# Memory stage written out straight, with the work at the ends of its batches in another order

**Trace summary.** How to read it: one execution, slowest core, us unless ns; L and a number is a source line. 1 busy time by engine, 2 the same in 40 slices (tenths; PEclk the granted TensorE clock), 3 DMA queues, 4 the chain that set the end, 5 groups by cost and what they waited for, 6 DMA issues and landing times. The chain is left out here.

```text
span 1740.7 us, 29569 instructions
## 1 busy us (share of the span) xinstructions
PE 1534.3 (88%) x11206; PEld 1276.1 (73%) x11206; DVE 1020.5 (59%) x1500; ACT 707.9 (41%) x1261; POOL 196.1 (11%) x210
## 2 busy tenths in 40 slices
PE   5776779898979979977658999999999999998998
PEld 3454557686766768865547899999899999767997
DVE  5554456666887775544556555555556555336665
ACT  2343124454534444423133444544445444324443
POOL 3330003000069700000000000000000000000000
PEclk9998889999998989988878999999999999998999
DMA  5120153211020023310041010101100120023331
GB/s 166 50 58 0 49 178 135 94 40 75 35 107 2 1 89 106 95 35 1 0 143 60 9 63 36 37 36 72 38 37 36 62 69 2 7 67 118 116 106 53
DMA packets 27787, 108.12 MB, mean 62 GB/s; under 512 B 5670, under 2 KB 7846, under 8 KB 23142
## 3 DMA queue, kind: packets, MB, share of 16 engines
q1 hardware_dynamic: 24486, 98.24, 16.6%
q0 software_dynamic: 2624, 7.77, 1.5%
q10 hardware_dynamic: 560, 0.46, 0.1%
HBM read 106.00 MB, written 0.46 MB: 61 GB/s over the span
## 5 line engine op out<-in xcount | busy, mean ns | idle before, releaser
L1871 PE MATMUL psum<-a_r_hi,a_p_store 125*128 125x256 f32 x1344 | 259.9, 279 | 3.7 <-issue 3.0
L1871 PEld LDWEIGHTS psum<-a_r_hi,a_p_store 125*128 125x128 f32 x1344 | 215.9, 188 | 10.6 <-issue 3.6
L2019 ACT CAST a_p_store<-psum 125x512 fp32r<-125x512 f32 x168 | 98.5, 586 | 290.8 <-PE psum L1887 290.7
L2145 DVE TENSOR_TENSOR a_p_store<-psum,a_p_store 125x512 fp32r<-125x512 f32 x168 | 116.2, 691 | 163.5 <-ACT a_p_store L2019 163.5
L1871 PE MATMUL psum<-a_r_lo,a_p_store 125*128 125x256 f32 x672 | 186.4, 277 | 0.0
L1102 ACT ACTIVATE c_feat<-psum 125x512 f32<-125x512 f32 x192 | 99.2, 604 | 93.1 <-PE psum L1000 93.1
L1848 PE MATMUL psum<-a_t_hi,a_q_hi 128*128 128x500 f32 x336 | 131.7, 448 | 3.0 <-issue 3.0
L1213 DVE SCALAR_TENSOR_TENSOR c_w_all<-c_feat,c_mask_now,c_w_all 125x1024 f32<-125x1024 f32 x88 | 116.9, 1328 | 28.4 <-ACT c_feat L1102 26.2
L1871 PEld LDWEIGHTS psum<-a_r_lo,a_p_store 125*128 125x128 f32 x672 | 126.8, 189 | 6.2
L2123 DVE TENSOR_REDUCE a_neg_max<-psum 128x1 f32<-128x1500 f32 x56 | 96.4, 1721 | 30.1 <-DVE a_inv L2137 20.7
L1848 PE MATMUL psum<-a_t_lo,a_q_hi 128*128 128x500 f32 x336 | 104.7, 393 | 0.0
(11 more groups left out here) (344 smaller groups left out, 3595.2 us busy)
## 6 DMA issues: line engine op xcount, KB each, us to landing
m_w<-in_m_pack SPq DMA_DIRECT2D x64, 448.0 KB, 3.3
c_ctx_t<-in_ctx_t SPq DMA_DIRECT2D x8, 1500.0 KB, 6.3
c_ctx_r<-in_ctx_r SPq DMA_DIRECT2D x8, 1500.0 KB
a_raw<-in_ctx_t SPq DMA_DIRECT2D x8, 1500.0 KB
a_raw<-in_ctx_r SPq DMA_DIRECT2D x8, 1500.0 KB
a_w<-in_a_w SPq DMA_DIRECT2D x32, 256.0 KB, 2.7
w_o<-in_w_o SPq DMA_DIRECT2D x1, 2048.0 KB, 15.1
f_w<-in_f_w SPq DMA_DIRECT2D x2, 1024.0 KB, 6.0
```

The source lines that it names most:

```text
L1871: ins = pe.matmul(ps[:, 7, 0:D], p[:, t, :], v[:, t, :], start=(t == 0 and m == 0), stop=(t == KT - 1 and m == 2))
L2019: act.copy(p_hi[:, 4 * u:4 * u + 4, :].rearrange("p t n -> p (t n)"), ps[0:KP, 6, :]).then_inc(p_hi_ready, 1)
L2145: dve.tensor_tensor(p_lo[:, p4, :].rearrange("p t n -> p (t n)"), ps[0:KP, 6, :], p_hi[:, p4, :].rearrange("p t n -> p (t n)").bitcast(F32 ...
```

**Timings so far.**

- time, median of 3: 1758.44 us (1757.82 to 1759.22)
- profiled execution, its own time: 1742.47 us
- its span: 1740.7 us
- its mean granted TensorE clock: 0.944
- PE busy: 1534.3 us (88%)
- DVE busy: 1020.5 us (59%)
- ACT busy: 707.9 us (41%)
- PE busy, 225 to 620 us (the memory stage): 345.2 of 395 us
- DVE busy, same stretch: 283.5 us

**Task.**

```python
# layer 1: attention over the context
scores = einsum('bsd,bmd->bsm', layernorm(x), ctx) / sqrt(256)
scores = where(mask[:, None, :], scores, -1e30)
attn = softmax(scores, axis=-1)
x = x + where(any(mask), einsum('bsm,bmd->bsd', attn, ctx), 0)
...
# layer 2, key side (16 heads of 16, 64 features each)
k = heads(ctx @ Wk.T + bk)
v = heads(ctx @ Wv.T + bv)
k_prime = relu(einsum('bhnd,fd->bhnf', k, Wkf)) * attention_mask
kv = einsum('bhnf,bhne->bhfe', k_prime, v)
k_sum = sum(k_prime, axis=2)
```

**Patch.** The loops over pairs are gone on TensorE, ScalarE and VectorE: each engine's program goes over `b` from 0 to 7 in straight code. At the end of the first batch of a pair, the transposes of the probabilities (`turn_probs`) precede the last `add_sums` and `key_sums`, and the product (`mix`) follows them. At the end of a second batch, the scores of the next pair precede the last `add_sums` and `key_sums`. The sums of a batch are turned between the third and the fourth key product of the next batch, and VectorE keeps them (`keep_kv`) after its third key part there; ScalarE copies them out of PSUM after the split of the next context. VectorE masks the next pair's scores after that split. The order of the PSUM banks for features changes, so that the last round leaves banks 0 and 1 free.

```diff
--- before.py
+++ after.py
@@ -788,7 +788,7 @@
 VW = 2 * HD2
 QUAD = 32
 ROUNDS = KT // 2
-FBANKS = (4, 5, 6, 0, 1, 2)
+FBANKS = (0, 1, 2, 4, 5, 6)
 BW = 2 * HD2 + 2
 FG = 512
 FH = FG // 2
@@ -925,10 +925,13 @@
 
                 pe.wait_ge(q_staged, Z + n + 1)
                 pe.wait_ge(added, Z + n)
-                pe.wait_ge(feat_act, Z + 2 * KT * 2 * n)
                 for k in range(2):
                     pe.wait_ge(t_in[k], DMA * (n + 1))
+                if n:
+                    pe.wait_ge(feat_act, Z + 2 * KT * 2 * n - 4)
                 for m in range(3):
+                    if n and m == 2:
+                        pe.wait_ge(feat_act, Z + 2 * KT * 2 * n - 3)
                     for c in range(DC):
                         for k in range(2):
                             ins = pe.matmul(ps[k * SP:(k + 1) * SP, m, 0:KN], q_pair[:, c, k * SP:(k + 1) * SP],
@@ -936,8 +939,9 @@
                                             start=(c == 0), stop=(c == DC - 1))
                 ins.then_inc(score_mm, 1)
 
-            def attend(n):
+            def turn_probs(n):
                 pe.wait_ge(exped, Z + n + 1)
+                pe.wait_ge(feat_act, Z + 2 * KT * (2 * n + 1) - 4)
                 for u in range(3):
                     if u == 2:
                         pe.wait_ge(turned_sb, Z + 3 * n + 1)
@@ -946,7 +950,8 @@
                         ins = pe.transpose(ps[0:KP, u % 2, x * P:(x + 1) * P], prob[:, t * KP:(t + 1) * KP],
                                            core.ident[:, :])
                     ins.then_inc(turned, 1)
-                turn_sums(2 * n)
+
+            def mix(n):
                 pe.wait_ge(turned_sb, Z + 3 * n + 3)
                 pe.wait_ge(r_in, 2 * DMA * (n + 1))
                 for t in range(KT):
@@ -961,6 +966,8 @@
                 pe.wait_ge(t_lo_ready, Z + DC * (b + 1))
                 for e in range(6):
                     g, m = e // 3, e % 3
+                    if e == 3 and b:
+                        turn_sums(b - 1)
                     if e >= 3:
                         pe.wait_ge(k_lo_ready, Z + 6 * b + e - 2)
                     for c in range(DC):
@@ -1044,8 +1051,9 @@
                                        core.ident[:, :])
                 ins.then_inc(sum_turned, 1)
 
-            def sequence(b):
-
+            scores(0)
+            for b in range(B):
+                n, second = b // 2, b % 2
                 keys(b)
                 values(b, 0)
                 for u in range(ROUNDS):
@@ -1054,15 +1062,15 @@
                         add_sums(b, u - 1)
                     if u + 1 < ROUNDS:
                         values(b, u + 1)
+                if not second:
+                    turn_probs(n)
+                elif n + 1 < PAIRS:
+                    scores(n + 1)
                 add_sums(b, ROUNDS - 1)
                 key_sums(b)
-
-            with pe.Fori(0, PAIRS) as n:
-                scores(n)
-                sequence(2 * n)
-                attend(n)
-                sequence(2 * n + 1)
-                turn_sums(2 * n + 1)
+                if not second:
+                    mix(n)
+            turn_sums(B - 1)
 
         @block.scalar
         def _(act):
@@ -1086,13 +1094,13 @@
                 act.activation(prob[:, :], prob[:, :], ACT.Exp, bias=neg_max[:, 0:1],
                                accum_out=sums[:, 0:1]).then_inc(exped, 1)
 
-            def sequence(b, after_keys=None):
+            def key_parts(b):
                 for e in range(6):
                     act.wait_ge(kt_mm, Z + 6 * b + e + 1)
                     act.activation(k_hi[:, e // 3, (e % 3) * KN:(e % 3 + 1) * KN], ps[:, 4 + e % 3, 0:KN],
                                    ACT.Identity, bias=b_k[:, e // 3:e // 3 + 1]).then_inc(k_hi_ready, 1)
-                if after_keys:
-                    after_keys()
+
+            def rounds(b):
                 for u in range(ROUNDS):
                     act.wait_ge(sum_mm, Z + (ROUNDS + 1) * b + u - 1)
                     act.wait_ge(key_summed, Z + KT * b + 2 * (u - 1))
@@ -1101,23 +1109,28 @@
                         for h in range(2):
                             act.activation(feat[:, u % 2, x, h, :], ps[0:KP, bank_of(u, 2 * x + h), :], ACT.Relu) \
                                 .then_inc(feat_act, 1)
-                act.wait_ge(sum_mm, Z + (ROUNDS + 1) * (b + 1))
-                act.wait_ge(sum_turned, Z + b)
-                act.copy(sums_sb[:, :], ps[:, 7, :]).then_inc(sum_sb, 1)
-
-            def pair(n, last):
-                sequence(2 * n, after_keys=lambda: exp(n))
+
+            def turned_probs(n):
                 for u in range(3):
                     act.wait_ge(turned, Z + 3 * n + u + 1)
                     act.copy(prob_t[:, 4 * u:4 * u + 4, :].rearrange("p t q -> p (t q)"),
                              ps[0:KP, u % 2, :]).then_inc(turned_sb, 1)
-                split_context(2 * n + 1, n, 1)
-                sequence(2 * n + 1)
-                if not last:
-                    split_context(2 * n + 2, n + 1, 0)
-            with act.Fori(0, PAIRS - 1) as n:
-                pair(n, last=False)
-            pair(PAIRS - 1, last=True)
+
+            def keep_sums(b):
+                act.wait_ge(sum_mm, Z + (ROUNDS + 1) * (b + 1))
+                act.wait_ge(sum_turned, Z + b)
+                act.copy(sums_sb[:, :], ps[:, 7, :]).then_inc(sum_sb, 1)
+
+            for b in range(B):
+                key_parts(b)
+                if b % 2 == 0:
+                    exp(b // 2)
+                rounds(b)
+                if b % 2 == 0:
+                    turned_probs(b // 2)
+                if b + 1 < B:
+                    split_context(b + 1, (b + 1) // 2, (b + 1) % 2)
+                keep_sums(b)
 
         @block.vector
         def _(dve):
@@ -1161,7 +1174,7 @@
                 link(dve.reciprocal(inv[:, :], sums[:, :]))
                 link(dve.tensor_tensor(inv[:, :], inv[:, :], any_key[:, :], ALU.mult))
                 dve.wait_ge(out_mm, Z + n + 1)
-                row = core.x_rows[:, bass.ds(n, 1), :].rearrange("p a d -> p (a d)")
+                row = core.x_rows[:, n, :]
                 dve.scalar_tensor_tensor(row, ps[:, 2, 0:D], inv[:, 0:1], row,
                                          ALU.mult, ALU.add).then_inc(added, 1)
 
@@ -1181,18 +1194,32 @@
                     for n in range(2 * FT2, FP8_TILES):
                         fp8.find_exponents(dve, link, n)
 
-            def sequence(b, after_three_keys=None, each_tile=None):
+            def keep_kv(b):
+                dve.wait_ge(sum_turned, Z + b + 1)
+
+                kv = ps[:, 3, 0:2 * P].rearrange("p (h w) -> p h w", w=QUAD)
+                k = ps[:, 3, 2 * P:4 * P].rearrange("p (h w) -> p h w", w=QUAD)
+                dst = kv_sums[:, b, :, :]
+                lo, hi = slice(0, FD2), slice(FD2, P)
+                link(dve.tensor_copy(dst[lo, :, 0:HD2], kv[lo, :, 0:HD2]))
+                link(dve.tensor_copy(dst[hi, :, HD2:2 * HD2], kv[hi, :, HD2:2 * HD2]))
+                link(dve.tensor_copy(dst[lo, :, 2 * HD2], k[lo, :, 0]))
+                dve.tensor_copy(dst[hi, :, 2 * HD2 + 1], k[hi, :, 0]).then_inc(sum_kept, 1)
+
+            def sequence(b, each_tile=None):
                 dve.wait_ge(v_sb, Z + ROUNDS * b)
                 dve.wait_ge(key_summed, Z + KT * b)
-                link(dve.tensor_copy(mask_now[:, :], mask2[:, bass.ds(b, 1), :].rearrange("p a t -> p (a t)")))
+                link(dve.tensor_copy(mask_now[:, :], mask2[:, b, :]))
                 for e in range(6):
                     dve.wait_ge(k_hi_ready, Z + 6 * b + e + 1)
                     at = slice((e % 3) * KN, (e % 3 + 1) * KN)
                     dve.scalar_tensor_tensor(k_lo[:, e // 3, at], ps[:, 4 + e % 3, 0:KN],
                                              b_k[:, e // 3:e // 3 + 1], k_hi[:, e // 3, at].bitcast(F32),
                                              ALU.add, ALU.subtract).then_inc(k_lo_ready, 1)
-                    if e == 2 and after_three_keys:
-                        after_three_keys()
+                    if e == 2 and b % 2 == 0:
+                        row_max()
+                    if e == 2 and b:
+                        keep_kv(b - 1)
                 for u in range(ROUNDS):
                     t = 2 * u
                     dve.wait_ge(v_mm, Z + ROUNDS * b + u + 1)
@@ -1215,32 +1242,18 @@
                                                      ALU.mult, ALU.add).then_inc(key_summed, 1)
                         if each_tile:
                             each_tile(t + x)
-                dve.wait_ge(sum_turned, Z + b + 1)
-
-                kv = ps[:, 3, 0:2 * P].rearrange("p (h w) -> p h w", w=QUAD)
-                k = ps[:, 3, 2 * P:4 * P].rearrange("p (h w) -> p h w", w=QUAD)
-                dst = kv_sums[:, bass.ds(b, 1), :, :].rearrange("p a h w -> p (a h) w")
-                lo, hi = slice(0, FD2), slice(FD2, P)
```

(32 more changed lines are left out.)

**Outcome.** The kernel now needs 1.7% less time.

| | before | after |
|---|---|---|
| median | 1758.16 us (1757.82 to 1759.22, 4 runs) | 1728.35 us (1726.59 to 1736.97, 4 runs) |
| ratio | | 0.9834, 95% interval 0.9802 to 0.9865 |
| span of the profiled execution | 1740.7 us | 1735.2 us |
| stage, first scores to last turned sums | 375.7 us | 347.7 us |

The kernel is 29.8 us faster. Each profile is of a single execution, and these two differ by 5.5 us only: what stands ahead of the changed stage, which is the same program, ended 13.5 us later in the second (first scores at 242.3 and 255.9 us), and what stands behind it took 9.0 us longer. So the profiles are compared by the length of the stage, which is 28.0 us shorter.

A forecast was written before the change was run, and what follows sets the result against it. The prediction took TensorE to bound the memory stage, losing time at batch ends. Savings of 16 us at three odd ends and 5 us at four even ones, 21 us in sum, took 1758.4 to about 1737 us, range 1728 to 1748.

The forecast's parts named there:

- the scores ran at the lower clock after the idle time: Odd batch's end: scores took 7.71 us, the first 4 us at 1.2 GHz; about 5.5 us at full clock.
- 16 us at three odd ends: Ends of odd batches on TensorE: net 5.5 us saved at each of three, 16 us in all.
- 5 at four even ones: Ends of even batches: transposing the probabilities earlier fills waits for relus, 1.3 us each at four ends, 5 us.
- 8 us freed at an odd end: Odd end: scores fill waits, kept sums come later, so next keys start near 333.7 us, not 341.7; frees 8 us.
- 0.5 us given back for the turn between key products: After an odd end: turning the old sums between the next batch's key products costs TensorE 0.5 us.
- the term of 2 us given back at each odd end: After an odd end: first key parts wait while VectorE writes masked scores, and it keeps old sums before the fourth; about 2 us.
- The way to a slower kernel: Straight code awaits instructions, some 3 us per batch beyond the gain; VectorE's queue delays even batches' features: 1765 us; slower 0.04.
- the loops' own time: Time between loop turns, part of the idle before the scores at odd ends; counted within the 8 us, no separate size.

**Why the prediction was right, and where its size was off.**

Main cause. The kernel fell from 1758.2 to 1728.4 us, and the changed stage from 375.7 to 347.7 us. About half of the 28.0 us, 12.4 to 14.1, came from TensorE's loop over pairs being written out, and the rest from the new order.

The loop. With TensorE's loop alone straight and nothing moved the stage took 363.3 us (12.4 less) and the kernel 1743.9 us against 1756.8. With all three loops straight the stage took 361.6 us (14.1 less), and with ScalarE's and VectorE's loops straight but TensorE's kept 376.1 (nothing). At its three turns TensorE stood idle for 3.3, 3.4 and 3.0 us with no other engine to wait for. At the first two the clock granted to it fell while it stood:

```profile
331.00:332.00 1.00, 0.00 (x0) 0.00 (x0) 0.57 (x4) 1.00 (x2) 0.00 (x0) 1.00 0.06 16
332.00:333.00 1.00, 0.00 (x0) 0.00 (x0) 0.97 (x2) 0.98 (x2) 0.00 (x0) 0.57 0.00 0
333.00:334.00 1.00, 0.02 (x2) 0.05 (x2) 1.00 (x2) 0.95 (x1) 0.00 (x0) 0.50 0.00 0
...
338.00:339.00 1.00, 1.00 (x5) 0.27 (x3) 0.31 (x2) 0.00 (x0) 0.00 (x0) 0.52 0.56 144
```

(Windows of the kernel before; the columns are PE, PEld, DVE, ACT and POOL busy, then the granted clock.) So the scores behind the first turn took 7.71 us, the first 5 us of them at 1.2 GHz, and 5.25 us at 2.4 GHz once the loop was straight. 3.3 and 2.5 us make the 5.8 us that the first odd end gained in the straight kernel of unchanged order. The third odd end keeps the two apart. There the clock was at 0.50 ahead of the turn already, fallen in a wait of 2.7 us for VectorE that followed one of 1.6 us. With the loop straight the idle 3.0 us went, the clock stayed low, the scores took 7.7 us instead of 8.1, and the end gained 3.4 us only.

The Trainium skill says why a turn can cost time ("Runtime: NRT & Kernel Launch", Instruction fetch mechanics): a taken branch to code outside the buffered pages waits for a DMA fetch of it. The trace agrees as far as it goes. The wait has the name `issue` and goes with that one loop, and the only DMA packet in the idle time from 330.67 to 333.98 us is one of 0.02 MB of the queue for instructions, at 331.1 us (at 423.0 and 524.7 us in the other two turns). Over the kernel that queue moved 84 packets before, 85 with the other engines' loops straight and 78 with TensorE's straight, so two fewer for each turn. That such a packet is what TensorE waits for, and that it takes the 3 us, no run shows.

The order. The other 13.9 us came on top of straight code: 7.7 us at the four even ends and 6.7 at the three odd ones (the small rest lies at the two ends of the stage). At even ends it is the early transposes of the probabilities: with them put back behind the key sums the stage took 358.8 us, 11.1 more, and the even ends were no shorter than in straight code of the old order (181.0 against 178.8 us). At odd ends the early scores by themselves were worth 2.7 us (the stage took 349.9 us with them put back, 2.2 more), and the rest, 4.0 us, was there without them. The later turn of the sums is what lets the scores pay: put back to the batch's end, the stage took 367.0 us, longer than in straight code of the old order, since the keys at the odd ends then wait 4.6, 4.6 and 6.4 us for a split that stands behind the kept sums. What each of these is worth depends on the others, so they don't add up to 13.9.

Point by point.

- Right: that TensorE loses its time at the ends of the batches, most at odd ones, and that the scores ran at the lower clock after the idle time. The forecast was 16 us at three odd ends and 5 at four even ones, 21 in all and 1737 us; the trace gives 22.0 and 6.4, and 0.5 less at the two ends of the stage. The measured 1728.35 us lies only just inside the range, 1728 to 1748.
- Right: 8 us freed at an odd end (8.6 measured at the first: 15.2 us against 6.6 from the sums before the last to the first key product), and 0.5 us given back for the turn between key products (0.6: the keys take 9.0 instead of 8.4 us).
- Wrong in size: the term of 2 us given back at each odd end, 6 in all, because VectorE writes the masked scores while the first key parts wait, and keeps the old sums before the fourth. It measured about nothing. From first key product to first features it is 10.6 us behind the first odd end, against 9.95 before, and the 0.6 us of the turn are all of it; over the whole stage TensorE waited once, 0.2 us, for a key part. VectorE did fall behind and caught up: the key parts came one behind the other at 0.68 us (three in 2.03), where before there were 0.35 to 0.63 us of idle time between them; the sums were kept in 1.0 us, and the last key part was done at 354.97 us, when TensorE had just ended the values' products (354.91) that stand ahead of the features. The wait that the term stands for does exist in straight code of the old order: 1.4 us over the stage there, and 3.7 with TensorE's loop alone straight. Why it is gone after the change was not tested; the turn now gives VectorE 0.6 us more between the key products.

```profile
348.33 2.03 DVE L1216 SCALAR_TENSOR_TENSOR c_k_lo<-psum,c_b_k,c_k_hi 128x500 fp32r<-128x500 f32 x3
...
350.28 1.70 DVE L1170 TENSOR_REDUCE c_neg_max<-c_prob 128x1 f32<-128x1500 f32 x1
351.90 0.27 DVE L1204 COPY kv_sums<-psum 64x128 f32<-64x128 f32 x1
...
352.94 2.03 DVE L1216 SCALAR_TENSOR_TENSOR c_k_lo<-psum,c_b_k,c_k_hi 128x500 fp32r<-128x500 f32 x3
...
355.03 0.39 PE L1007 MATMUL psum<-c_wf_hi,c_k_hi 64*125 64x256 f32 x2
```

- The even ends were set at 1.3 us each and gave 2.0, 1.5, 2.1 and 0.8.
- The third odd end gave 5.4 us instead of 8.3: batch 5 also has VectorE find the exponents of the weights, and TensorE waited 6.9 us for the split behind them. Where the scores stood made no difference there (51.8 us for that batch either way). The forecast took all three odd ends for alike, and so counted some 3 us of gain that did not come; the 2 us given back at each end took off 6 us of gain that did. It is luck that these two misses partly cancel.
- The way to a slower kernel, straight code that leaves engines waiting for instructions, did not come: in the stage after the change no matmul waits on `issue`, and over the kernel the instruction queue moved 78 packets, not more than the 84 before.
- Wrong in cause, though the sum is the same: the prediction put the 8 us of an odd end down to the scores being moved and the sums being turned later, with the loops' own time as an unsized part of them. The loop was the larger part: straight code with nothing moved gave 5.8 and 6.1 us of the 8.3 and 8.4 at the first two odd ends, the clock included.

**What to carry to other kernels.**

When the busiest engine runs a hardware loop with a long body, look at the idle time at each turn for a wait put down to `issue` and at the granted clock behind it; written out straight, that one engine's loop gave 12 of 28 us here, and the loops of the others nothing. Then fill what remains: put work that is already ready (transposes, the next scores) ahead of products that wait for the last relu, and take work for the old batch out of the chain that feeds the next one's first products; early work pays only if that chain is clear. A queue that grows on a less busy engine costs nothing if it empties before the point at which the busy one needs it, as VectorE's key parts did here; its exponents of the weights, which did not, cost a wait of 6.9 us.

**What the runs showed of the hardware.**

- A turn of TensorE's loop over a pair cost 3.0 to 3.6 us of idle time, three times in three turns, also with the other engines' loops written out.
- The granted clock fell to 0.50 in that idle time at two of the three turns, after several shorter waits (0.5 to 0.8 us each); with only the shorter waits left it stayed at 1.00, though TensorE was busy for 0.78 of 2 us (334 to 336 us in the kernel with straight loops). At the third odd end it fell to 0.50 without a turn, during a wait of 2.7 us that followed one of 1.7 us (the kernel with straight loops).
- ScalarE loaded its table at the start of each turn of its loop (1.28 us, three times in the stage) and once with the loop written out; it had idle time there, and with its loop and VectorE's written out the stage was no shorter (376.1 us).
